# The second batch's keys in the attention over latents: normed alone, scaled by GpSimd, turned by groups of heads

## The edit

The norms are now made in three steps: the first batch, the second batch's keys alone (in slot 0), and the second batch's queries. The second batch's keys are multiplied by their inverse norms on GpSimd, between its two tiles of slot 2, where VectorE did it in slot 1. One query projection moves from slot 1 to slot 0, and the copy and squares of the key tile 2 move ahead of `c_exps(1, 1)` on ScalarE. The turns are now a group of keys and a group of queries in slot 1 and again in slot 2. The scores of slots 4 and 5 use the regular banks and come in the regular order, but for slot 4, whose first tile comes just after the turned probabilities of slot 2 and whose second after its values. On VectorE the reciprocal of a slot's second tile now comes behind the masking of the next slot's first tile.

```diff
@@ -391,9 +391,9 @@
         START_BANK = dict(zip(START, (5, 2, 6, 4, 6, 1, 4, 6, 0, 5)))
         RAMP = [("p", "v", 1)]
 
-        BESIDE_SLOT = {0: ([], [("p", "k", 2), ("p", "k", 3)], []),
-                       1: ([], [("p", "q", 2), ("p", "q", 3)], [("tq", 1, 0), ("tq", 1, 2)]),
-                       2: ([], [("p", "v", 2), ("p", "v", 3)], [("tk", 1, 0), ("tk", 1, 2)]),
+        BESIDE_SLOT = {0: ([], [("p", "k", 2), ("p", "k", 3), ("p", "q", 2)], []),
+                       1: ([], [("p", "q", 3)], [("tk", 1, 0), ("tq", 1, 0)]),
+                       2: ([], [("p", "v", 2), ("p", "v", 3)], [("tk", 1, 2), ("tq", 1, 2)]),
                        4: ([], [("o", 0, 0)], [])}
 
         EARLY = [("p", "k", 2)]
@@ -444,6 +444,8 @@
 
             return [slice(0, NT), slice(NT, TOK)] if u == L.units - 1 else [slice(0, TOK)]
 
+        NORMS = ((1, 5), (7, 9), (5, 7))
+
         def sum_at(kind, t):
 
             return 1 + 4 * (t // 2) + 2 * (kind == "k") + t % 2
@@ -454,7 +456,7 @@
         PT_BANKS = (2, 3, 7)
         N_BANKS, L_BANKS = (7, 3), (1, 3)
 
-        SCORE_BANKS = {(m, t): {(0, 1): (2, 7), (1, 0): (4, 3), (4, 1): (5, 6), (5, 1): (5, 6)}.get((m, t), (0, 1)) for m in range(SLOTS) for t in range(2)}
+        SCORE_BANKS = {(m, t): {(0, 1): (2, 7), (1, 0): (4, 3)}.get((m, t), (0, 1)) for m in range(SLOTS) for t in range(2)}
 
         LAST_PT_BANKS = (0, 1, 7)
 
@@ -537,6 +539,17 @@
                     p = sc[:, m % 3, it, :]
                     ins_ = pool.tensor_tensor(p, p, smalls[m % 3][:, 3, it:it + 1].to_broadcast([P, KEYS]), ALU.mult)
                 ins_.then_inc(c_pn, 1)
+
+            def second_keys():
+
+                pool.wait_ge(c_rq, 2)
+                pool.wait_ge(c_qk, KEPT.index(("p", "k", 3)) + 1)
+                for t in (2, 3):
+                    keys = k32[:, t, :].rearrange("p (h c) -> p h c", c=C1)
+                    at = sum_at("k", t) * H1
+                    ins_ = pool.tensor_tensor(keys, keys, rqb[:, 1, at:at + H1].unsqueeze(2).to_broadcast([P, H1, C1]),
+                                              ALU.mult)
+                ins_.then_inc(c_kn, 1)
 
             def w0_lo_part(u):
                 pool.wait_ge(w0_hi_made, u + 1)
@@ -609,6 +622,8 @@
             for m in range(SLOTS):
                 for t in range(2):
                     p_normed(m, t)
+                    if (m, t) == (2, 0):
+                        second_keys()
                 if m == SLOTS - 1:
                     pool.wait_ge(r_given, 6)
                     inverse_root(rs[:, 1, 0:2], c_mv[:, :, 1], 2, 11).then_inc(r_made, 1)
@@ -912,10 +927,8 @@
                         pe.wait_ge(c_lat, 1)
                     if (m, t) == (1, 1):
                         pe.wait_ge(c_sm, 2)
-                elif (m, t) == (4, 1):
-                    pe.wait_ge(c_tk, len(TK))
                 else:
-                    pe.wait_ge(c_sm, {(5, 0): 18, (5, 1): 20, (6, 0): 22}.get((m, t), 4 * m + 2 * t))
+                    pe.wait_ge(c_sm, 4 * m + 2 * t)
                 for half in range(2):
                     part = slice(64 * half, 64 * half + 64)
                     pe.matmul(bank[SCORE_BANKS[m, t][half]][:, 0:KEYS], qcT[part, b, g, t * P:(t + 1) * P], kcT[part, b, g, :],
@@ -994,19 +1007,19 @@
                     first, second, third = beside(m)
                     for w in first:
                         c_work(w)
-                    if m + AHEAD < SLOTS and m not in (2, 3):
+                    if m + AHEAD < SLOTS and m != 2:
                         c_scores(m + AHEAD, 0)
                     for kt in range(3) if m < SLOTS - 1 else (2,):
                         c_turn_p(m, kt)
                     if m == SLOTS - 2:
                         c_turn_p(m + 1, 0)
                         c_turn_p(m + 1, 1)
+                    if m == 2:
+                        c_scores(4, 0)
                     for w in second:
                         if w not in EARLY:
                             c_work(w)
-                    if m == 3:
-                        c_scores(5, 0)
-                    elif m + AHEAD < SLOTS and m != 2:
+                    if m + AHEAD < SLOTS and m != 2:
                         c_scores(m + AHEAD, 1)
                     if m == SLOTS - 1:
                         pe.wait_ge(c_o, SLOTS - 2)
@@ -1015,13 +1028,10 @@
                     c_values(m)
                     if m == SLOTS - 1:
                         c_out(1, (2,))
+                    if m == 2:
+                        c_scores(4, 1)
                     for w in third:
                         c_work(w)
-                    if m == 2:
-                        c_scores(4, 0)
-                        c_scores(4, 1)
-                    if m == 3:
-                        c_scores(5, 1)
                 pe.wait_ge(S_OF[L1.name].rows, 1)
                 turn_half(L1, 0)
                 pe.wait_ge(c_o, SLOTS)
@@ -1178,7 +1188,7 @@
 
             def c_norms(b):
 
-                n0, n1 = (H1, 5 * H1) if b == 0 else (5 * H1, 9 * H1)
+                n0, n1 = (n * H1 for n in NORMS[b])
                 act.wait_ge(c_floor, b + 2)
                 inverse_root(rqb[:, 1, n0:n1], rqb[:, 2, n0:n1], rqb[:, 0, n0:n1], 0.0, 3 + b, c_rq)
 
@@ -1286,32 +1296,30 @@
                     c_work(w)
                 c_exps(0, 1)
                 c_exps(1, 0)
+                for w in EARLY:
+                    c_work(w)
                 c_exps(1, 1)
                 for m in range(SLOTS):
                     first, second, third = beside(m)
                     for w in first:
                         c_work(w)
-                    if m == 3:
-                        c_exps(4, 0)
                     c_p_in(m, (0, 1, 2) if m < SLOTS - 1 else (2,))
                     if m == SLOTS - 2:
                         c_p_in(m + 1, (0, 1))
-                    if m == 3:
-                        c_exps(4, 1)
-                    elif m + AHEAD < SLOTS and m != 2:
+                    if m == 2:
+                        c_norms(2)
+                    if m + AHEAD < SLOTS:
                         c_exps(m + AHEAD, 0)
                     for w in second:
-                        c_work(w)
-                    if m + AHEAD < SLOTS and m not in (2, 3):
+                        if w not in EARLY:
+                            c_work(w)
+                    if m == 0:
+                        c_norms(1)
+                    if m + AHEAD < SLOTS:
                         c_exps(m + AHEAD, 1)
-                    if m == 1:
-                        c_norms(1)
                     c_o_in(m)
                     for w in third:
                         c_work(w)
-                    if m == 3:
-                        c_exps(5, 0)
-                        c_exps(5, 1)
 
             pass_a()
             ffn(L0)
@@ -1624,24 +1632,18 @@
 
             def c_norms(b):
 
-                n0, n1 = (1, 5) if b == 0 else (5, 9)
-                dve.wait_ge(c_ss, n1)
+                n0, n1 = NORMS[b]
+                dve.wait_ge(c_ss, (5, 7, 9)[b])
                 dve.tensor_scalar(rqb[:, 0, n0 * H1:n1 * H1], ss[:, n0:n1, :].rearrange("p j h -> p (j h)"), 1e-24, None,
                                   ALU.max).then_inc(c_floor, 1)
 
-            def scaled_keys(b):
-
-                dve.wait_ge(c_rq, b + 1)
-                if b == 0:
-                    for h0 in (0, H1 // 2):
-                        for t in range(2):
-                            ins_ = scaled(k32[:, t, :], bank_of(("p", "k", t))[:, :], sum_at("k", t), h0, h0 + H1 // 2)
-                        ins_.then_inc(c_kn, 1)
-                    return
-                dve.wait_ge(c_qk, KEPT.index(("p", "k", 2 * b + 1)) + 1)
-                for t in (2 * b, 2 * b + 1):
-                    ins_ = scaled(k32[:, t, :], k32[:, t, :], sum_at("k", t))
-                ins_.then_inc(c_kn, 1)
+            def scaled_keys():
+
+                dve.wait_ge(c_rq, 1)
+                for h0 in (0, H1 // 2):
+                    for t in range(2):
+                        ins_ = scaled(k32[:, t, :], bank_of(("p", "k", t))[:, :], sum_at("k", t), h0, h0 + H1 // 2)
+                    ins_.then_inc(c_kn, 1)
 
             def c_masked(m, t):
 
@@ -1714,7 +1716,7 @@
                 for w in START[:4]:
                     c_work(w)
                 c_norms(0)
-                scaled_keys(0)
+                scaled_keys()
                 c_low(1)
                 c_masked(0, 0)
                 c_masked(0, 1)
@@ -1723,35 +1725,28 @@
                 c_reciprocals(0, 1)
                 c_masked(1, 1)
                 c_reciprocals(1, 0)
-                c_reciprocals(1, 1)
                 for m in range(SLOTS):
                     first, second, third = beside(m)
-                    if m == 3:
-                        c_masked(4, 1)
+                    if m != 2 and m + AHEAD < SLOTS:
+                        c_masked(m + AHEAD, 0)
+                    if m in (0, 1, 3, 4, 5):
```

(25 more changed lines are left out.)

## The program it belongs to

```python
x = x + tanh(g_xattn[0]) * L0_xattn(layernorm(x), ctx)      # pass A
x = x + tanh(g_ffn[0])   * L0_ffn(layernorm(x))             # 4 experts, 2 chosen
x = x + tanh(g_xattn[1]) * L1_xattn(ctx, layernorm(x))      # pass C: the change acts here
x = x + tanh(g_ffn[1])   * L1_ffn(layernorm(x))             # 8 experts, 4 chosen, and a shared one

def L1_xattn(x, latents):        # x: 64 context rows, latents: 256 rows, 8 heads of 64
    q  = latents @ Wq
    kv = concat([x, latents]) @ Wkv          # 320 keys
    q = q / max(norm(q), 1e-12) * q_scale    # norm over each head's 64 columns
    k = k / max(norm(k), 1e-12) * k_scale
    sim  = 8.0 * q @ k.T                     # masked
    attn = softmax(sim)
    return layer_norm((attn @ v) @ Wo)
```

## Where the time went without the edit

| what | us |
|---|---|
| median of 3 runs (209.29 to 209.88) | 209.58 |
| the profiled execution's own time | 209.44 |
| its span on the profiled core, the slowest | 207.5 |
| PE busy over the span | 178.2 |
| DVE busy | 132.1 |
| ACT busy | 130.0 |
| POOL busy | 127.7 |

### Profiler output for the unedited kernel

One profiled execution on the slowest core, in us unless ns is written; L12 is line 12 of the kernel. 1 busy time (PEld: TensorE's weight loads), 2 busy tenths in 40 slices (PEclk: granted clock), 3 DMA queues, 4 the chain that ended last, 5 costly groups with the idle time before them and its releaser, 6 DMA issues.

```text
span 207.5 us, 3090 instructions; the slowest of 8 cores (206.4 to 207.5 us)
## 1 busy us (share of the span) xinstructions
PE 178.2 (86%) x955; PEld 129.8 (63%) x955; DVE 132.1 (64%) x347; ACT 130.0 (63%) x291; POOL 127.7 (62%) x144
## 2 busy tenths in 40 slices
PE   1379798889999796999979889799869999999983
PEld 1256676568887465654665465557747788888861
DVE  3459538676566958377873667575588556666562
ACT  3069638999766568698995878841366454454451
POOL 0569974699589746069864499952024955656640
PEclk9995899999999997899999999999999999999999
DMA  5999999500000000000000000000000000000001
GB/s 117 278 272 327 321 322 331 229 0 0 5 0 0 0 3 2 0 2 0 0 3 0 0 0 3 0 2 3 0 0 0 2 3 0 0 0 0 3 0 52
DMA packets 4994, 11.82 MB, mean 57 GB/s; under 512 B 497, under 2 KB 2290, under 8 KB 4850
## 3 DMA queue, kind: packets, MB, share of 16 engines
q1 hardware_dynamic: 4258, 10.07, 15.2%
q0 software_dynamic: 144, 1.18, 1.7%
q10 hardware_dynamic: 576, 0.38, 1.1%
HBM read 11.36 MB, written 0.26 MB: 56 GB/s over the span
## 4 chain that ended last, share of the span: by engine, by line
PE 46%; ACT 16%; DVE 14%; POOL 12%; issue 6%; DMA 2%; POOLq 1%; ACTq 0%; DVEq 0%
PE bank L761 16%; PE bank L773 10%; ACT sc L1234 6%; POOL w_lo L507 4%; DVE sc L1655 4%; POOL h_lo L530 4%; PE bank L954 3%; PE bank L632 3%; DMA first<-in_first 2%; PE bank L745 2%; PE bank L870 2%; ACT sq L1196 2%; PE bank L837 2%; DVE small L1659 2%; PE bank L893 2%
## 5 line engine op out<-in xcount | busy, mean ns | idle before, releaser
L530 POOL TENSOR_TENSOR h_lo<-h,h_hi 128x512 fp32r<-128x512 f32 x38 | 48.7, 1294 | 32.1 <-ACT h_hi L1131 32.0
L507 POOL TENSOR_TENSOR w_lo<-w_raw,w_hi 128x384 fp32r<-128x384 f32 (+1 forms) x40 | 40.5, 1035 | 10.1 <-DVE g L1509 2.9
L1121 ACT ACTIVATE act_t<-bank 128x512 f32<-128x512 f32 (+2 forms) x42 | 23.9, 578 | 25.3 <-PE bank L761 25.3
L1523 DVE TENSOR_TENSOR h<-act_t,bank 128x512 f32<-128x512 f32 x36 | 24.6, 686 | 22.6 <-ACT act_t L1121 22.4
L538 POOL TENSOR_TENSOR sc<-sc,small 128x320 f32<-128x320 f32 x32 | 22.5, 724 | 16.0 <-DVE small L1666 15.6
L1131 ACT CAST h_hi<-h 128x512 fp32r<-128x512 f32 (+2 forms) x42 | 24.7, 595 | 4.3 <-DVE h L1520 2.0
L761 PE MATMUL bank<-xs_hi,w_hi 128*128 128x512 f32 (+1 forms) x68 | 26.9, 396 | 0.0
L761 PE MATMUL bank<-xs_lo,w_hi 128*128 128x512 f32 (+1 forms) x68 | 26.7, 393 | 0.0
L761 PE MATMUL bank<-xs_hi,w_lo 128*128 128x512 f32 (+1 forms) x68 | 26.7, 393 | 0.0
L1534 DVE TENSOR_TENSOR h<-h,bank 128x512 f32<-128x512 f32 x36 | 24.2, 685 | 2.9
L1234 ACT ACTIVATE sc<-sc,small,rqb 128x320 f32<-128x320 f32 x32 | 20.7, 648 | 6.2 <-DVE small L1659 6.1
(11 more groups left out here) (220 smaller groups left out, 345.4 us busy)
## 6 DMA issues: line engine op xcount, KB each, us to landing
w_raw<-in_w SPq DMA_DIRECT2D x7, 576.0 KB, 19.1
w_raw<-in_w SPq DMA_DIRECT2D x8, 384.0 KB, 8.0
sel<-in_sel POOLq DMA_DIRECT2D x1, 1152.0 KB, 12.3
wa_raw<-in_wa SPq DMA_DIRECT2D x2, 384.0 KB, 10.4
w_raw<-in_w SPq DMA_DIRECT2D x1, 573.0 KB, 23.6
x_res<-in_x SPq DMA_DIRECT2D x2, 128.0 KB, 5.3
wA<-in_wA SPq DMA_DIRECT2D x1, 256.0 KB, 3.0
wo<-in_wo SPq DMA_DIRECT2D x1, 256.0 KB, 10.1
```

The lines of the kernel that those rows point to most:

```text
L507: return pool.tensor_tensor(lo[:, at:at + width], raw[:, at:at + width], hi[:, at:at + width].bitcast(F32), ALU.subtract)
L530: pool.tensor_tensor(h_lo[0:w, u % HS_BUFS, :], h32[0:w, u % H_BUFS, :], h_hi[0:w, u % HS_BUFS, :].bitcast(F32), ALU.subtract).then_inc(S. ...
L1121: act.activation(act_t[0:w, u % 2, part], a_bank(u)[0:w, part], ACT.Silu).then_inc(S.silu, 1)
L1523: ins_ = dve.tensor_tensor(h, a, b, ALU.mult)
```

## On the chip

The edit cost 1.0% of the run time.

| | before | after |
|---|---|---|
| median of 5 runs, us | 209.46 (209.18 to 209.88) | 211.89 (210.86 to 212.22) |
| ratio, with its 95% interval | | 1.0101 (1.0073 to 1.0129) |
| span of the profiled core, us | 207.5 | 209.9 |
| spans of the eight cores, us | 206.4 to 207.5 | 207.7 to 209.9 |

The change makes the kernel 1.0% slower. In the profile of the kernel after the slowest core is 7, in that of the kernel before it is 4, and a core's pass C begins anywhere from 84.3 to 86.4 us of its span.

A forecast was written before the change was run, and what follows sets the result against it. The prediction took ScalarE to set the pace while fed; closing its hole gives 2.4 us, later reciprocals and the early key tile roughly cancel, so 209.58 - 2.3 = 207.3 us, range 205.9 to 209.2.

The forecast's parts named there:

- The hole on ScalarE closes: From 107 to 124 us, starting the key chain some 5 us earlier lets ScalarE's 12.53 us take 14.6, giving 2.4 us.
- GpSimd's new work is hidden: In slot 2, two key multiplications, about 2.24 us, delay the second probabilities within nearly 4 us of slack before TensorE's turn.
- The early key tile takes some tenths back: The key tile moved before slot 0, with slot 4's second scores, costs about what the later reciprocal gives, some tenths.
- TensorE and GpSimd have room.: In pass C, both engines were said to have room for the change; no size given.
- The later reciprocal ... may give some tenths more.: On VectorE, the later reciprocal lets masking overlap the exponentials, perhaps giving some tenths of a us more.
- What is saved should reach the end.: Behind pass C work is unchanged and starts when the last rows are ready, so 2.3 us comes off the end.
- The named way to the other side: GpSimd's wait for norms and the early key tile cost slots 0-2 about 3 us, hole returns 2: 210.5 us; slower 0.09.

## Afterwards

### Why the prediction was wrong

**The outcome.** The forecast was 207.3 us and faster; the change made the kernel slower, 211.89 against 209.46 us, ratio 1.0101. The main cause is TensorE's clock. After a wait of 2.3 us for GpSimd, ahead of the last slot's turned probabilities, it was granted at 0.50 for some 3 us on seven of eight cores. Slot 7's values then came 53.7 to 53.9 us after the pass's first scores; on the one core that kept 1.00, they came at 52.3 us, as before the change. With one spare multiplication of 1.02 us put into that wait, behind the last masking, and nothing else changed, the clock held and the kernel took 209.46 us, ratio 1.0019 (0.9991 to 1.0047).

**What made the wait long.** The part of the change that moves each slot's second reciprocal on VectorE behind the next slot's masking. The wait was 1.34 us in the kernel before and 1.35 us in the changed kernel with these reciprocals put back, which took 209.42 us, ratio 1.0003. It was 1.9 us in the kernel before with only the reciprocals of slots 5 and 6 moved, which took 211.49 us, ratio 1.0076, with the clock down on three cores. In all of them slot 7's probabilities were turned 48.1 to 48.3 us after the first scores; what differs is how early TensorE is done with the work ahead of them.

**The hole on ScalarE closes.** Right for the stretch in which it was read, from 107 to 124 us, and said to be worth 2.4 us: ScalarE was busy 12.53 us there before and 13.86 after. Slot 4's first scores came 4.7 us sooner, and GpSimd began slot 4's probabilities 2.4 us sooner. From slot 3's values to slot 5's 1.6 us were gained. But from 124 to 130 us ScalarE fell from 5.14 to 3.95 us, with a wait of 1.77 us ahead of slot 6's exponentials: the hole had moved by two slots.

**GpSimd's new work is hidden.** Right. The estimate was 2.24 us for the two multiplications, the trace has 2.04. TensorE turned slot 2's probabilities 1.8 us after they were done.

**The early key tile takes some tenths back.** Right in kind. Slots 0 to 2 lost 0.7 us, from 23.5 to 24.2 us at slot 2's values. TensorE now waits 0.8 us for VectorE's copy of slot 1's turned probabilities, which stands behind a reciprocal, and slot 4's first scores, 0.8 us of work, stand ahead of slot 2's values. How the 0.7 us divide is not shown by a run.

**"TensorE and GpSimd have room."** This is the step that failed, for both engines. TensorE was busy 5.82 of 6 us from 118 to 124 us already before the change, and 5.82 and 5.91 of 6 from 118 to 130 us after it, so slot 6's first scores came only 0.2 us sooner (37.3 us after the first scores against 37.5), and ScalarE and GpSimd had to wait for them. GpSimd had room only in the hole, where it was idle 5.20 us. In the regular slots it was busy 5.69 of 6 us, which stood in the very rows from which ScalarE's share was taken: four multiplications of probabilities (2.94 us) and two low parts of weights (1.96 us) fill 4.9 us of a slot of 5.03 us. An engine that full keeps a lead only while it never waits; what it once waits it cannot make up. From the start of slot 4's to the end of slot 7's probabilities GpSimd took 17.76 us before (116.21 to 133.97) and 20.13 us after (114.42 to 134.55). That is 2.37 us more, all of the 2.4 us that it had started sooner, and it is idle time: the waits in its rows sum to 4.0 us in that stretch, against 1.2 before. With two of GpSimd's low parts moved behind slot 7's multiplications, slot 7's probabilities were turned at 47.2 us instead of 48.2: this much GpSimd itself held back. The rest of the 2.4 us did not come even then.

**"The later reciprocal ... may give some tenths more."** It did, on TensorE: with all reciprocals back in their old place, slot 0's values came 0.6 us and slot 5's 0.8 us later. But nothing of it reached slot 7, and by the longer wait it cost the clock, so this step had the wrong sign for the kernel's time.

**"What is saved should reach the end."** Nothing reached slot 7. The lead of 1.0 us at slot 5's values turned into TensorE's wait, which grew from 1.34 to 2.29 us, and the forecast had no price for a longer wait. Behind slot 7's values every changed kernel also took 0.3 us more to the end of the span than the kernel before, with the clock at 1.00 too. The named way to the other side, slots 0 to 2 losing 3 us, did not happen either: its time of 210.5 us was nearer, but by another road.

**What stays open.** The slower clock explains 1.5 us of the slowest core's 2.4 us. Another 0.6 us is that this core began the pass later, within the scatter of the cores (84.3 to 86.4 us after), and 0.3 us lies behind slot 7's values, where TensorE's last multiplications come within 0.02 us of where they were and only the very end is later. No cause was found for it; it stayed in all four kernels made from the changed one (69.5 to 69.7 us behind slot 7's values, against 69.3).

Whether the length of the wait alone decides the clock is open too: 2.3 us lowered it on seven cores of eight, 1.9 us on three of eight, and another wait of TensorE, of 1.8 us at the start of pass C in every kernel, on 8 of the 64 profiled cores; behind the waits of 0.5 to 1.4 us ahead of slot 7 it was 1.00 on all 48 cores.

The loss at the start of pass C is 1.5 us, and it probably makes up most of the scatter of the kernel before (208.99 to 210.90 us): of the 53 executions of it that were timed beside the later runs, 24 took more than 209.8 us, and in 22 of these the slowest core had a mean clock of 0.991, 0.975 or 0.974, as cores have whose profile shows this loss (0.991 and 0.974), and so it had in only 2 of the other 29. That a core with both losses then sets the time of the changed kernel is argued from this and not shown.

### What to carry to other kernels

When the busiest engine of a stage is to be fed sooner, add up the work per slot of every other engine, TensorE too, in the regular slots and not in the hole: one that is at 97% there turns what it waits into a lasting loss. Before making TensorE arrive sooner at a wait that does not move, put spare work into that wait, or move other work of the late engine behind it. The order of small operations on a lightly loaded engine, here the reciprocals on VectorE, decided how long TensorE waited elsewhere, and by that its clock.

### What the runs showed of the hardware

Behind a wait of TensorE of about 2 us its clock was halved, on some cores and not on others of the same execution. In the kernel before with later reciprocals alone, all eight cores waited 1.9 us; three fell to 0.50 and five kept 1.00. One of the three ran at 0.50 to 0.56 from 134 to 140 us and at 0.73 in the 2 us after. At the start of pass C, 1.80 to 1.84 us of waiting were followed by 0.50 on 8 of 64 cores, and the work from there to the first scores took 5.17 us instead of 3.69. The Trainium skill, in TensorE: Matmul & The Clock Gate, "What's actually happening", says that the gate that follows TensorE's activity has only two settings, half and full; the stretches of this case agree, with 0.50 and 1.00 where a stretch holds no step and values between only where it holds one.

VectorE was slower beside a busy GpSimd. In the kernel before, the same two normalizations of 128 columns took 1.96 us while GpSimd made low parts and 0.60 us while it was idle:

```profile
137.50 1.95 POOL L507 TENSOR_TENSOR w_lo<-w_raw,w_hi 128x384 fp32r<-128x384 f32 x2
137.56 1.96 DVE L1376 TENSOR_SCALAR xn<-x_res,mv,rs 128x128 f32<-128x128 f32 x2 [1.10 <-POOL rs L518]
...
145.56 0.60 DVE L1376 TENSOR_SCALAR xn<-x_res,mv,rs 128x128 f32<-128x128 f32 x2 [1.10 <-POOL rs L518]
```

The scaling of the second keys took VectorE 2.62 us beside a busy GpSimd, and GpSimd 2.04 us, so GpSimd was not the slower engine for it here. The Trainium skill, in GPSIMD Engine Reference, "Specifications", names the interfaces to the on-chip memory as shared between the two engines, with contention for VectorE instructions in a two-port mode or with two inputs in that memory. The scaling of the keys has two such inputs and fits this; whether the normalizations, with one tensor as input, run in such a mode no run here shows.
